# Computing six context projections by Strassen's seven products over pairs of tiles, in three passes

## The edit

The context rows are now taken as 12 units of two tiles (250 rows), and the units are gone through three times, once for each layer's keys and values: 36 units, numbered `n`, with `kind(n)` 0, 1 and 2 for layers 1, 2 and 3. In all but the first unit of each pass the 250 x 512 by 512 x 1024 product is cut in 2 x 2 blocks and computed by seven block products (Winograd's form of Strassen's scheme), each of two matmuls of 128 x 512; the first unit of a pass uses sixteen matmuls. GpSimd makes the four sums of context blocks for each unit, VectorE the four sums of weight blocks for each pass, and VectorE the seven sums of results, one of whose terms ScalarE copies out of PSUM. The keys of layer 3 are computed like the others, row by row, and turned by transposes; their bias is then added by ScalarE in four activations a tile, that of the values by GpSimd. The layer 1 keys are scaled by their inverse norms on ScalarE, in four activations a tile, where VectorE did it in one. The two transposing steps of a unit are placed inside the next unit. The context is loaded in three buffers of 250 columns, each pass anew. The weight preparation is spread in pieces over the units, and the spline coefficients move from the last batch of the context stage into the first attention.

```diff
--- before.py
+++ after.py
@@ -389,311 +402,626 @@
...
+            w0, w1 = R.get(2 * KT * D, kt=KT, e=2 * D), R.get(2 * KT * D, kt=KT, e=2 * D)
+            turned = R.get(8 * D, m=4, kt=2, e=D)
...
+            fk = Area(R1, 8192).get(6 * D, rows=SP, n=6, e=D)
+            kst = Area(R1, 10240).get(2 * NG * SP, j=2, g=NG, k=SP)
...
+            cT = A.get(3 * KT * 2 * SP, s=3, kt=KT, k=2 * SP)
+            sums = A.get(16 * SP, s=2, m=4, kt=2, k=SP)
+            u2, u3, c11, c21 = (A.get(D, rows=SP) for _ in range(4))
+            one = [A.get(D, rows=SP) for _ in range(2)]
+            two = [A.get(D, rows=SP) for _ in range(2)]
+            vst = A.get(4 * D, rows=SP, s=2, j=2, e=D)
...
+            def tiles(n):
+                return [divmod(2 * (n % UNITS) + j, NS) for j in range(2)]
...
+            def banks(n):
+                return bank[4 * (n % 2):4 * (n % 2) + 4]
+            def closing(n):
+                if n < 0:
+                    return []
+                if kind(n) == 1:
+                    return [(n, "kv")] * (n in finished) + [(n, "quant")] * (n in quantized)
+                return [(n, "T0"), (n, "T1")]
...
+                def load(n):
+                    (b, s), (b1, s1) = tiles(n)
+                    if b == b1:
+                        sp.dma_start(cT[:, n % 3], io.ctxT[:, b, :, s * SP:(s + 2) * SP]
+                                     ).then_inc(sem(f"context_cT{n % 3}"), 16)
+                    else:
+                        for j, (b, s) in enumerate(tiles(n)):
+                            sp.dma_start(cT[:, n % 3, :, j * SP:(j + 1) * SP], io.ctxT[:, b, :, s * SP:(s + 1) * SP]
+                                         ).then_inc(sem(f"context_cT{n % 3}"), 16)
...
+                def close(n):
+                    if n < 0:
+                        return
+                    k, _, _, v = banks(n)
...
+                    if kind(n) == 0:
+                        if n == 0:
+                            pe.wait_ge(sem("context_small"), 16 * 7)
+                        vector.wait(pe, n, "v1" if plain(n) else "w")
+                        scalar.wait(pe, n, "kn0")
+                    else:
+                        vector.wait(pe, n, "v1" if plain(n) else "w")
+                    src = two[0 if kind(n) == 0 else n % 2]
+                    transposes(pe, [(v[:, g * SP:(g + 1) * SP], src[:, g * P:(g + 1) * P]) for g in range(NG)], ident
+                               ).then_inc(made.sem, 1)
+                    if kind(n) == 0:
+                        scalar.wait(pe, n, "kn1")
+                    else:
+                        vector.wait(pe, n, "k1")
+                    src = two[1] if kind(n) == 0 else c21
+                    transposes(pe, [(k[:, g * SP:(g + 1) * SP], src[:, g * P:(g + 1) * P]) for g in range(NG)], ident
+                               ).then_inc(made.sem, 1)
+                def free(n, i):
...
+                for n in range(NU):
+                    w = w1 if kind(n) == 1 else w0
+                    at = cT[:, n % 3]
+                    b0, b1, b2, b3 = (b[0:SP, :] for b in banks(n))
+                    loaded(pe, n)
+                    if plain(n):
+                        pe.wait_ge(sem(("context_w0", "context_w1", "context_wv")[kind(n)]), (16, 16, 32)[kind(n)])
+                        free(n, 0)
+                        product(pe, b0, [(at[:, kt, 0:SP], w[:, kt, 0:D]) for kt in range(KT)]).then_inc(made.sem, 1)
+                        if n == 0:
+                            pe.wait_ge(sem("context_wv"), 16)
+                        free(n, 1)
+                        product(pe, b1, [(at[:, kt, 0:SP], w[:, kt, D:2 * D]) for kt in range(KT)]).then_inc(made.sem, 1)
+                        close(n - 1)
+                        free(n, 2)
+                        product(pe, b2, [(at[:, kt, SP:], w[:, kt, 0:D]) for kt in range(KT)]).then_inc(made.sem, 1)
+                        free(n, 3)
+                        product(pe, b3, [(at[:, kt, SP:], w[:, kt, D:2 * D]) for kt in range(KT)]).then_inc(made.sem, 1)
+                        continue
+                    s1, s2, s3, s4 = (sums[:, n % 2, m] for m in range(4))
+                    t1, t2, t3, t4 = (turned[:, m] for m in range(4))
+                    free(n, 0)
+                    product(pe, b0, [(at[:, i, 0:SP], w[:, i, 0:D]) for i in range(2)]).then_inc(made.sem, 1)
+                    free(n, 1)
+                    product(pe, b1, [(at[:, 2 + i, 0:SP], w[:, 2 + i, 0:D]) for i in range(2)]).then_inc(made.sem, 1)
+                    pe.wait_ge(sem("context_sums"), n - kind(n))
+                    pe.wait_ge(sem("context_turned"), kind(n) + 1)
+                    free(n, 2)
+                    product(pe, b2, [(s2[:, i], t2[:, i]) for i in range(2)]).then_inc(made.sem, 1)
+                    free(n, 3)
+                    product(pe, b3, [(s3[:, i], t3[:, i]) for i in range(2)]).then_inc(made.sem, 1)
+                    scalar.wait(pe, n, "p1")
+                    product(pe, b0, [(s1[:, i], t1[:, i]) for i in range(2)]).then_inc(made.sem, 1)
+                    close(n - 1)
+                    vector.wait(pe, n, "k0")
+                    product(pe, b1, [(at[:, 2 + i, SP:], t4[:, i]) for i in range(2)]).then_inc(made.sem, 1)
+                    vector.wait(pe, n, "u2")
+                    product(pe, b2, [(s4[:, i], w[:, 2 + i, D:2 * D]) for i in range(2)]).then_inc(made.sem, 1)
...
+                def normalize(n, j):
+                    act.wait_ge(sem("context_norms"), 2 * n + j + 1)
+                    if n:
+                        made.wait(act, n - 1, f"T{j}")
+                    src = c21 if j else c11
+                    for g in range(NG):
+                        ins = act.activation(two[j][:, g * P:(g + 1) * P], src[:, g * P:(g + 1) * P], ACT.Copy,
+                                             scale=rk[:, j, g:g + 1])
+                    ins.then_inc(scalar.sem, 1)
+                def exponential(n, j):
+                    vector.wait(act, n, f"k{j}")
+                    if n == UNITS:
+                        vector.wait(act, n - 1, "ss1")
+                        made.wait(act, n - 1, f"T{j}")
+                    src = c21 if j else c11
+                    act.activation(one[j], src, ACT.Relu, scale=-1.0).then_inc(scalar.sem, 1)
+                    scalar.wait(act, n, f"re{j}")
+                    act.activation(two[j], one[j], ACT.Exp, scale=-1.0).then_inc(scalar.sem, 1)
...
+                for n in range(NU):
+                    if not plain(n):
+                        made.wait(act, n, "m1")
+                        vector.wait(act, n - 1, "k1")
+                        act.copy(u3, banks(n)[0][0:SP, :]).then_inc(scalar.sem, 1)
+                    if n and kind(n - 1) == 0:
+                        normalize(n - 1, 1)
+                    if kind(n) == 0:
+                        vector.wait(act, n, "k0")
+                        if n:
+                            vector.wait(act, n - 1, "ss1")
+                        act.activation(one[0], c11, ACT.Square).then_inc(scalar.sem, 1)
+                    if kind(n) == 1:
+                        exponential(n, 0)
+                    absolute(n, 0)
+                    close(n - 1)
+                    if kind(n) == 0:
+                        normalize(n, 0)
+                    absolute(n, 1)
+                    if kind(n) == 0:
+                        vector.wait(act, n, "k1")
+                        act.activation(one[1], c21, ACT.Square).then_inc(scalar.sem, 1)
+                    if kind(n) == 1:
+                        exponential(n, 1)
...
+                def first_key(n):
+                    if n:
+                        late = "v1" if plain(n - 1) else "v0"
+                        vector.wait(dve, n - 1, ("ss1", "fk1", late)[kind(n - 1)])
+                        if kind(n - 1) == 0:
+                            scalar.wait(dve, n - 1, "kn0")
+                    made.wait(dve, n, "k0")
+                    if kind(n) == 2:
+                        dst = two[n % 2]
+                        if n >= 2 * UNITS + 2:
+                            made.wait(dve, n - 2, "T0")
+                    else:
+                        dst = c11
+                    b0, b1, _, _ = (b[0:SP, :] for b in banks(n))
+                    if plain(n):
+                        ins = dve.tensor_copy(dst, b0)
+                    else:
+                        scalar.wait(dve, n, "p1")
+                        ins = dve.tensor_tensor(dst, b1, u3, ALU.add)
+                    ins.then_inc(vector.sem, 1)
+                def second_key(n):
+                    made.wait(dve, n, "k1")
+                    if kind(n) == 2 and not plain(n):
+                        made.wait(dve, n - 1, "T1")
+                    if n and kind(n - 1) == 0:
+                        scalar.wait(dve, n - 1, "kn1")
+                    _, b1, b2, _ = (b[0:SP, :] for b in banks(n))
```

(176 more changed lines are left out.)

598 lines of the change are left out of this document (313 added, 285 removed).

## The program it belongs to

```python
# layer 1
k_ctx = (h_ctx_kv @ wk_ctx).reshape(B, T, NUM_KV_HEADS, HEAD_DIM)
v_ctx = (h_ctx_kv @ wv_ctx).reshape(B, T, NUM_KV_HEADS, HEAD_DIM)
k_ctx = rms_norm(k_ctx, k_norm_w)
...
# layer 2
kvp = kv @ Wkv.T
k, v = jnp.split(kvp, 2, axis=-1)
k = _feature_map(k.reshape(B, S, H, hd).transpose(0, 2, 1, 3))   # where(x > 0, x + 1, exp(x))
v = v.reshape(B, S, H, hd).transpose(0, 2, 1, 3)
kv_summary = jnp.einsum('bhsd,bhse->bhde', k, v)
k_sum = k.sum(axis=-2)
...
# layer 3
kv = cond @ wkv.T + bkv
k, v = jnp.split(kv, 2, axis=-1)
```

## Where the time went without the edit

| | value |
|---|---|
| time before, median of 3 runs | 2093.32 us |
| lowest and highest | 2074.71 and 2094.96 us |
| time of the profiled execution | 2074.72 us |
| its span | 2072.9 us |
| PE busy over the span | 1985.6 us (96%) |
| DVE busy | 1150.0 us (55%) |
| ACT busy | 826.5 us (40%) |
| POOL busy | 188.0 us (9%) |
| chain that ended last | PE 85%, DVE 10%, ACT 2% |

### Its profile

One profiled execution on the slowest core, in us unless ns is written; L12 is line 12 of the kernel. 1 busy time (PEld: TensorE's weight loads), 2 busy tenths in 40 slices (PEclk: granted clock), 3 DMA queues, 4 the chain that ended last, 5 costly groups with the idle time before them and its releaser, 6 DMA issues.

```text
span 2072.9 us, 28060 instructions
## 1 busy us (share of the span) xinstructions
PE 1985.6 (96%) x10192; PEld 1133.8 (55%) x10216; DVE 1150.0 (55%) x2593; ACT 826.5 (40%) x1734; POOL 188.0 (9%) x464
## 2 busy tenths in 40 slices
PE   8999999999899898999999999999889989989999
PEld 3444444544666543555555556566544456657665
DVE  1325455249321384776666668678656568873321
ACT  1333133411211263555555456455532246653331
POOL 1011110100000031111111111111010000000000
PEclk9999999999999999999999999999989989999999
DMA  6364433532462241111111121130000332210000
GB/s 241 141 223 179 178 138 131 230 143 110 155 216 65 84 177 50 50 54 44 47 44 48 44 105 52 53 114 18 23 19 11 111 118 94 99 58 6 12 12 16
DMA packets 64794, 192.44 MB, mean 93 GB/s; under 512 B 11474, under 2 KB 29906, under 8 KB 58943
## 3 DMA queue, kind: packets, MB, share of 16 engines
q1 hardware_dynamic: 62931, 152.90, 21.7%
q0 software_dynamic: 1728, 37.75, 4.7%
HBM read 124.61 MB, written 49.50 MB: 84 GB/s over the span
## 4 chain that ended last, share of the span: by engine, by line
PE 85%; DVE 10%; ACT 2%; issue 2%; DMA 1%; SPq 1%; POOL 0%; DVEq 0%; ACTq 0%
PE psum L120 59%; PE psum L113 9%; PE psum L2818 5%; PE psum L1747 5%; PE psum L1703 5%; PE psum L2624 2%; PE psum L1192 1%; DVE R L1368 1%; DVE small L2697 1%; DVE R L1367 1%; DMA R<-in_wkv 1%; DVE WK L2703 0%; SPq L439 0%; DVE WK L1358 0%; PE psum L540 0%
## 5 line engine op out<-in xcount | busy, mean ns | idle before, releaser
L120 PE MATMUL psum<-R,WK 128*125 128x512 f32 (+10 forms) x2520 | 902.5, 506 | 23.0 <-DMA WK<-in_ctxT 7.5
L120 PEld LDWEIGHTS psum<-R,WK 128*125 128x125 f32 (+4 forms) x2534 | 412.7, 171 | 422.1 <-issue 341.9
L113 PE MATMUL psum<-small,WK 112*125 112x112 f32 (+5 forms) x2032 | 278.3, 267 | 36.2 <-DVE WK L1887 6.3
L113 PEld LDWEIGHTS psum<-small,WK 112*125 112x125 f32 (+5 forms) x2032 | 222.6, 154 | 140.1 <-issue 79.0
L120 PE MATMUL psum<-WK,R 128*32 128x128 f32 (+3 forms) x1752 | 201.2, 358 | 4.8 <-ACT WK L2655 1.9
L120 PEld LDWEIGHTS psum<-WK,R 128*32 128x32 f32 (+3 forms) x1752 | 109.4, 136 | 69.3 <-issue 23.8
L120 PE MATMUL psum<-R 128*128 128x224 f32 (+4 forms) x576 | 135.0, 380 | 12.6 <-DVE R L2087 11.2
L120 PE MATMUL psum<-X,WK 128*112 128x375 f32 (+1 forms) x512 | 126.5, 369 | 0.1
L1813 ACT ACTIVATE WK<-psum,small 112x487 f32<-112x487 f32 x128 | 97.0, 758 | 73.1 <-DVE small L1905 63.3
L120 PEld LDWEIGHTS psum<-X,WK 128*112 128x112 f32 x512 | 86.3, 176 | 72.5 <-issue 36.4
L120 PEld LDWEIGHTS psum<-R 128*128 128x128 f32 (+2 forms) x576 | 89.6, 169 | 57.8 <-issue 38.5
(11 more groups left out here) (246 smaller groups left out, 2246.8 us busy)
## 6 DMA issues: line engine op xcount, KB each, us to landing
R<-in_wf POOLq DMA_DIRECT2D x6, 4096.0 KB, 13.9
d_w<-R POOLq DMA_DIRECT2D x6, 2048.0 KB, 19.4
R<-d_w SPq DMA_DIRECT2D x6, 2048.0 KB, 9.5
WK<-in_ctxT SPq DMA_DIRECT2D x16, 750.0 KB, 6.3
d_v<-WK SPq DMA_DIRECT2D x16, 750.0 KB
R<-in_wq SPq DMA_DIRECT2D x7, 1024.0 KB, 9.8
R<-in_wo SPq DMA_DIRECT2D x6, 1024.0 KB, 17.4
d_k<-X SPq DMA_DIRECT2D x8, 750.0 KB, 5.1
```

Of the source, the lines that this page charges most:

```text
L113: ins = pe.transpose(dst, src, idn[0:k, 0:k])
L120: ins = pe.matmul(dst, lhs, rhs, start=k == 0, stop=k == len(pairs) - 1)
```

## Timing with the edit

The kernel now needs 2.7% more time.

The changed kernel takes 2143.44 us (median of 4 runs, 2137.2 to 2144.12), the kernel before 2086.68 us in the same comparison: a ratio of 1.027, 95% interval 1.0207 to 1.0333.

What follows compares the result with a forecast made beforehand. TensorE was taken to bound the context stage: 40 us less work, minus 9 us for start, handovers and coefficients, gave 31 us less, 2093 to about 2062 us (2044 if runs fall faster); predicted 2058 us, between 2034 and 2082.

Steps and rivals of the forecast that it cites:

- TensorE's work shrinks by 40 us: Context stage: 54 us fewer from 510 float32 matmuls, 14 us back for 96 more layer 3 key transposes.
- Few waits in the units, 4 us for handovers: Context units: few waits expected; 4 us added for handovers inside units and coefficients delaying VectorE in the first attention.
- VectorE's work per unit: Context units of about 13.4 us: VectorE's sums, reductions and ternary pieces take 13 us in the worst, far less in most.
- the banks' lifetimes: Context units: each bank has a whole unit to come free, so few waits were expected.
- The chain of result sums as the strongest way to the other side, 1.8 us a unit: Context units: a late link across ScalarE, VectorE, TensorE costs 65 us over 36 units, ending at 2127 us; slower overall 0.07.
- 5 us at the start: Stage start: TensorE waits 5 us, as the second unit needs weights summed by VectorE after constants land at 19.7 us.
- DMA covered by three buffers: Context stage: small-packet stores and repeated loads add to a DMA share of 0.5; three buffers should cover that.
- Coefficients in the first attention: First attention: coefficients now delay VectorE there; priced together with handovers inside the units at 4 us.
- 31 us: Whole kernel: the net gain forecast, 40 us less TensorE work minus 9 us of waits, from 2093 to about 2062 us.

## Looking back

### Why the prediction was wrong

The main cause: seven times in the context stage GpSimd makes a sum over the partitions of a weight matrix (`partition_all_reduce`). The profile gives six of them 0.40 us of busy time and one 1.28, but with its input at hand such a sum holds GpSimd for 13 to 18 us. The changed kernel uses GpSimd in every unit of about 13 us for sums of context blocks, for which TensorE waits, and puts VectorE's first ternary piece, which needs the sum, right behind it in the same unit. With these seven instructions replaced by a cheap one with the same input and output (it leaves the sum across the partitions out), the changed kernel fell from 2143.4 to 2067.7 us, by 75.8 us, and the kernel before did not change (ratio 1.0007, 0.9969 to 1.0045). By the profiles, 59.4 us of what they cost are gaps of TensorE in the context stage and 12.2 us the lower clock that came with the gaps.

Point by point, as the prediction went:

- **TensorE's work shrinks by 40 us: right.** From the first matmul of the stage to the first attention, with gaps over 0.5 us taken off, TensorE took 519.6 us before and 480.6 us in the changed kernel without the sums over the partitions, 39.0 us less. In the changed kernel itself it took 492.8 us; the 12.2 us between are the lower clock: the same 1020 matmul instructions took 464.4 us with the gaps and 452.4 us without. The granted clock was 0.66 and 0.60 of full speed, a mean between its levels of 1.2 and 2.4 GHz, in the two 20 us stretches in which TensorE was idle for 14 and 12 us, and 1.00 again in the stretch behind each; the 28 instructions behind three of the large gaps took 13.8 to 14.4 us, and 12.2 us where no gap stood before them.
- **Few waits in the units, 4 us for handovers: wrong, and this is the step that failed.** The prediction added up VectorE's work per unit (13 us in the worst units) and the banks' lifetimes, and left GpSimd out of the sum; it had been 9% busy before. It did not follow what the ternary piece itself waits for. Measured: TensorE's gaps in the stage came to 86.2 us behind the first load, against 2.3 us before. Four of them, 14.8, 11.7, 15.5 and 16.1 us, stand right behind a sum over the partitions. In three VectorE waited for the threshold, in the fourth GpSimd itself was late with the context sums.
- **The chain of result sums as the strongest way to the other side, 1.8 us a unit: wrong in its mechanism, though it named the right side.** It would have shown as a gap in every unit. With the sums over the partitions gone, there were nine gaps in the 36 units, 19.2 us in all; one of 6.9 us stood behind a store, and the other eight had 0.5 to 2.7 us each, 12.4 us together. With all units by sixteen matmuls, which have no such chain, there were two, of 1.7 and 0.8 us. So the chain and the fuller engines cost something here and there, not 1.8 us in every unit. Not all of the eight are the chain's: in front of the largest, 2.7 us, VectorE waited 2.4 us for the ternary threshold, and another, 2.3 us, is the wait for summed weights told next.
- **5 us at the start: wrong, it was nothing.** The first matmul came at 7.89 us against 7.46, and no gap followed in the first 59 us. VectorE began at 14.05 us, not at 19.7, and its four sums of weights ended at 23.3 us, in time. The wait came in the second pass instead: in its first unit VectorE stood 5.7 us for ScalarE's share of a weight matrix before it summed the new weights, and TensorE, whose program waits for these sums, went on 0.1 us after the last of them, behind a gap of 2.4 us.
- **DMA covered by three buffers: mostly right.** No unit waited for its context. What was not foreseen is the single buffer of turned keys: ScalarE waited for its store to land, which cost TensorE 7.4 us in one unit and 6.8 us at the end of the stage.
- **Coefficients in the first attention: a part of the 4 us in the sum, 4.6 us by themselves.** The splitting of the coefficients by VectorE and their copies by ScalarE now stand in front of a transpose, which waited 4.6 us for the last copy, so this alone is more than the 4 us set down for it and all handovers together. Behind the context stage the changed kernel needs 11.8 us more than before, 5.9 us without the sums over the partitions. The rest of the 11.8 us wasn't taken apart; the granted clock there, 0.66 in the 20 us around the handover and 0.91 in the 40 us behind, against 0.83 and 1.00 before, has a part in it.

Together: 57.6 us more in the context stage are 39.0 us less work, 12.2 us lower clock, 84.0 us more gaps (86.24 less 2.26), and 0.4 us later start. Work is here what is left of the stage without its gaps, so this sum must close; what supports the term for the clock is that the matmul instructions by themselves took 12.0 us less without the gaps.

GpSimd's hold reaches TensorE by more than one way. With the first ternary piece done a unit later, VectorE no longer waited, but the time fell only to 2124.0 us (ratio 1.0172, 1.0091 to 1.0254): GpSimd was late with the context sums, 34.3 us in four gaps. With those sums made ahead as well, it was 2137.9 us (ratio 1.0251, 1.019 to 1.0313, not told apart from the other): the inverse roots were late, and ScalarE, which waited for one for 19.6 us, was late with the copy that stands behind in its program, 31.1 us in three gaps. In the second pass GpSimd has no roots and stands ready before the input is there; the sum then starts 0.1 us after VectorE's result, the threshold comes 8 to 11 us after it, and the gaps of TensorE behind three such sums were only 3.1, 3.7 and 1.6 us.

Why the sum holds GpSimd so long is seen only in part. The trace has a pair of MODIFY_POOL_CONFIG entries in front of each sum and a second pair right behind it. In the four sums whose input was at hand, GpSimd stood 5.8, 6.5, 9.4 and 9.9 us in front; behind the sum it stood 6.8 to 8.1 us in all seven, and 7.0 to 8.7 us in the kernel before. There GpSimd waited for VectorE's result in front of six of its seven sums, and each of the six started 0.1 us after it, so the time in front went by during the wait. The Trainium skill, GPSIMD Engine Reference, section Instruction dispatch, says that the first call of a freshly loaded GpSimd routine pays for loading its code, some 6 us, with nothing in the profile for it. By that the gap in front of the sum is a load, and the trace agrees for two sums (5.8 and 6.5 us), while the other two took 9.4 and 9.9 us, for which no run shows the reason. That the gap behind is the way back to the ordinary routines, as the second pair of entries suggests, is my reading, not shown by a run.

Even without these sums the change would have been worth less than forecast: a ratio of 0.9903 (0.9872 to 0.9933) where 31 us, a ratio of 0.985, had been expected. With the seven products against sixteen matmuls in that kernel the gain was 31.7 us, of 50 us of work saved; 22 us went into gaps of TensorE.

### What to carry to other kernels

Before work is put on an engine that looks idle, or is moved nearer to what it depends on, look in the timeline at how long that engine is really held: the idle time named "issue" in front of the sum and behind it belonged to it here, 13 to 18 us for 0.40 us of busy time. Work off the path can be slow as long as its result is asked for late enough and the engine owes nothing else; once the engine has a duty in every unit of 13 us, one hold of that length stops all who wait for it, and moving one consumer only uncovers the next. In programs that run in order on each engine, ask of a late result not only who reads it, but what stands behind the reader.

### What the runs showed of the hardware beside this

- The sum over the partitions, 128x1, takes 0.40 us of busy time and, in the four that made the large gaps, 13.1 to 17.6 us from the end of the GpSimd instruction ahead of it to the start of the one behind it.
- GpSimd and VectorE slow each other. GpSimd's subtraction of 128x250 took 0.63 us at its median, but 2.42 us where it ran beside VectorE's ternary instruction with two inputs from on-chip memory (VectorE's from 168.64 to 171.15 us, GpSimd's from 169.22 to 171.64); VectorE's comparison with the threshold, of 128x1920, took 1.65 us just before, beside GpSimd's first two sums of that unit, and 1.21 us in the unit behind, with no sum of GpSimd beside it. The Trainium skill, SBUF — State Buffer, section Who interferes with whom, says that such a VectorE instruction shares a read port with GpSimd and that one of them is blocked until the other is done; the ends of the two instructions agree with it. Busy time of GpSimd in the profile includes that wait.
- Cutting an operation in pieces for a scale or a bias of its own costs ScalarE more than the data: four activations of 125x128 took 1.28 us, where one VectorE instruction of 125x512 had done it in 0.69 us, and where ScalarE's own activations of 125x512 took 0.63 us. TensorE did not wait for them in the changed kernel.
